# A sort, a convolution and a combine in one kernel: sort steps in halves around each turn, seven scatter groups per strip, fills moved to ScalarE

**Trace summary.** One profiled execution on the slowest core, in us unless ns is written; L12 is line 12 of the kernel. 1 busy time (PEld: TensorE's weight loads), 2 busy tenths in 40 slices (PEclk: granted clock), 3 DMA queues, 4 the chain that ended last, 5 costly groups with the idle time before them and its releaser, 6 DMA issues. The chain is left out here.

```text
span 10785.5 us, 111540 instructions
## 1 busy us (share of the span) xinstructions
PE 4563.0 (42%) x31813; PEld 2715.7 (25%) x31813; DVE 5474.9 (51%) x14162; ACT 3929.5 (36%) x9657; POOL 6184.6 (57%) x6259
## 2 busy tenths in 40 slices
PE   0011777777758997873222222223223223223000
PEld 0011555555544444541111111111111101101000
DVE  9987999999986775541121121121121112112487
ACT  0011888888854554332121111112112112112255
POOL 0000555555532224667777777777777777777675
PEclk9755999999978998876666666666666666666555
DMA  0000111111121223543222222222222222222366
GB/s 20 2 0 34 40 39 38 39 41 38 39 78 55 62 62 100 141 121 55 44 46 49 44 46 49 44 42 53 44 42 53 44 42 53 44 42 48 134 250 244
DMA packets 1326096, 663.81 MB, mean 62 GB/s; under 512 B 1058255, under 2 KB 1239100, under 8 KB 1320764
## 3 DMA queue, kind: packets, MB, share of 16 engines
q1 hardware_dynamic: 1142396, 576.49, 19.5%
q0 software_dynamic: 183104, 80.22, 5.7%
HBM read 344.86 MB, written 313.71 MB: 61 GB/s over the span
## 5 line engine op out<-in xcount | busy, mean ns | idle before, releaser
L1832 POOL DMA_INDIRECT gr_rec<-rec,gr_idx x4096 | 3954.2, 965 | 1248.8 <-issue 1248.0
L1853 PE MATMUL gr_p_h<-gr_tT,gr_w 128*128 128x512 f32 x1568 | 849.4, 696 | 3671.7 <-ACT gr_hT L1887 3638.7
L1972 DVE TENSOR_SCALAR gr_pen<-gr_same 128x64 f32<-128x64 f32 x64 | 13.7, 213 | 3170.6 <-DMA gr_rec<-rec,gr_idx 3170.6
L1853 PEld LDWEIGHTS gr_p_h<-gr_tT,gr_w 128*128 128x128 f32 x1568 | 347.6, 227 | 4154.9 <-ACT gr_hT L1887 3723.8
L544 POOL TENSOR_TENSOR at_sq<-at_qk 128x256 f32<-128x256 f32 x392 | 290.2, 740 | 1844.1 <-ACT at_qk L594 1843.9
L1900 ACT ACTIVATE gr_ee<-gr_dd 128x512 f32<-128x512 f32 x64 | 40.3, 629 | 3588.0 <-DVE gr_dd L1991 3588.0
L1858 PE MATMUL gr_p_y<-gr_hT,gr_w 128*128 128x512 f32 x1568 | 688.9, 592 | 0.0
L1952 DVE STREAM_TRANSPOSE gr_z<-gr_yb 128x2048 f32<-128x2048 f32 x98 | 226.5, 2311 | 902.8 <-issue 491.5
L1887 ACT ACTIVATE gr_hT<-gr_p_h,gr_b 128x512 f32<-128x512 f32 x784 | 517.6, 688 | 191.7 <-PE gr_p_h L1853 191.0
L2140 POOL DMA_INDIRECT cb_a<-scan,cb_idx x392 | 499.0, 1273 | 133.7 <-issue 122.4
L1340 POOL DMA_INDIRECT adst<-co_rec,co_idx x448 | 424.5, 948 | 223.3 <-issue 123.1
(11 more groups left out here) (358 smaller groups left out, 13212.1 us busy)
## 6 DMA issues: line engine op xcount, KB each, us to landing
y<-gr_z SPq DMA_DIRECT2D x392, 256.0 KB, 5.4
cb_y<-y SPq DMA_DIRECT2D x28, 3584.0 KB, 13.2
gr_rec<-rec,gr_idx POOLq DMA_INDIRECT x4096, 2.3
scan<-gr_out SPq DMA_DIRECT2D x64, 768.0 KB, 3.8
at_xs<-in_x_win SPq DMA_DIRECT2D x56, 448.0 KB, 3.8
x<-at_x SPq DMA_DIRECT2D x56, 448.0 KB, 4.2
ff_x<-x SPq DMA_DIRECT2D x56, 448.0 KB, 3.4
x<-ff_x SPq DMA_DIRECT2D x784, 32.0 KB
```

The costliest lines, as they stand in the source:

```text
L1832: nc.gpsimd.indirect_dma_start(out=rec[s][:, j, :], out_offset=None, in_=rec_dram, in_offset=bass.IndirectOffsetOnAxis(ap=idx[s][:, j:j + ...
L1853: nc.tensor.matmul(p_h[m % 4][:, :], w1[:, P * m:P * (m + 1)], tT[b.k][:, :], start=True, stop=True).then_inc(S["hp"], 1)
```

**Old kernel.**

| what | value |
|---|---|
| median of 3 runs | 10784.39 us (10778.33 to 10784.59) |
| the profiled execution's own time | 10787.32 us, span 10785.5 us |
| busy: PE, DVE, ACT, POOL | 42%, 51%, 36%, 57% of the span |
| stretch 0 to 500 us (sort) | DVE busy 466.43 us |
| stretch 500 to 1000 us (sort) | DVE busy 454.36 us |
| convolution's scatters, first and last start | 4175.6 and 4800.5 us |
| copy of a strip's records by ScalarE, starts of two strips in a row | 4511.15 and 4520.21 us |
| graph stage: first instruction, first gather of edges | 4812.24 and 4823.61 us |
| combine's gathers, first and last start | 10065.6 and 10707.4 us |
| combine's gathers, median and longest | 999 ns and 3100 ns |

**Task.**

```python
x = x + L0_conv(ln(x))          # 8x8 shifted windows, 8 heads, attention
t = t + L0_ffn(ln(t))           # top half of the tokens by score: gelu(sel @ w1) @ w2 times score, written back
x = x + L1_conv(ln(x), w)       # 3x3 convolution, activations and weights quantized to 2 bits
t = t + L1_ffn(ln(t), edges)    # below
# L1_ffn: graph attention over 524288 random edges and one loop per token
h = x @ W_gat                                     # 16 features: 4 heads x 4 experts
e = leaky_relu((h*att_src).sum(-1)[src] + (h*att_dst).sum(-1)[dst], 0.2)
alpha = segment_softmax(e, dst)
agg = segment_sum(h[src] * alpha, dst) + b_gat
scores = layernorm(agg).mean(heads)               # one score per expert
w = softmax of the top 2 scores
out = sum over 4 experts of w[expert] * (gelu(x @ W1 + b1) @ W2 + b2)
```

**Modification.** Four places change. In the sort, the steps just before and just after a turn are each issued in two parts (two min and two max instructions, each on half of the columns, as interleaved pieces), and chunks 0, 1, 4, 5 are flipped, turned and moved ahead of 2, 3, 6, 7. After a flip VectorE moves chunks 0, 1, 4, 5, 2, 6 and ScalarE the other two; otherwise VectorE moves chunk 5 and ScalarE seven. In the convolution the 896 tokens of a strip are handled as 7 groups of 128 in place of 8 rows of 112; the scatter takes its indices straight from the whole table, VectorE copies none, and x3's store has a semaphore and a place ahead of its own. In the graph stage the first indices are loaded ahead of the constants, and the extra gather of the head records comes behind the first 64. In the combine, ScalarE fills the tile, up to two blocks ahead, and the gathers read their indices from the whole table.

```diff
+            PARTS = ((0, 1, 4, 5), (2, 3, 6, 7))
+            FLIPPED, PLAIN = ((0, 1, 4, 5), (2, 6)), ((5,), ())
...
 # ScalarE, flip
-                        act.wait_ge(stepped.sem, s)
-                        for c in range(NCH):
+                        for r in range(2):
+                            act.wait_ge(stepped.sem, steps[r])
+                            for c in PARTS[r]:
...
 # ScalarE, turn
-                        for c in range(0, NCH, 2):
-                            act.wait_ge(turned.sem, t + c + 1)
+                        for n, c in enumerate(PARTS[0] + PARTS[1]):
+                            if c not in own[0] + own[1]:
+                                act.wait_ge(turned.sem, t + n + 1)
...
 # TensorE, turn
-                    pe.wait_ge(stepped.sem, s)
...
-                    for c in range(NCH):
-                        if f and t // NCH % 2 == 0:
-                            pe.wait_ge(scaled.sem, f - NCH + c + 1)
+                    for n, c in enumerate(PARTS[0] + PARTS[1]):
+                        if n % 4 == 0:
+                            pe.wait_ge(stepped.sem, steps[n // 4])
+                        if f:
+                            pe.wait_ge(scaled.sem, f - NCH + n + 1)
...
+                def halves(tile, d, part):
+
+                    if d == 2048:
+                        cols = tile[:, :].rearrange("p (two half i) -> p two half i", two=2, half=2)
+                        return cols[:, 0, part, :], cols[:, 1, part, :]
+                    if d == 1:
+                        cols = tile[:, :].rearrange("p (quad half g two) -> p quad half g two", quad=2, half=2, two=2)
+                        return cols[:, :, part, :, 0], cols[:, :, part, :, 1]
+                    cols = tile[:, :].rearrange("p (quad half g two i) -> p quad half g two i", quad=2, half=2, two=2, i=d)
+                    return cols[:, :, part, :, 0, :], cols[:, :, part, :, 1, :]
...
 # VectorE, a step beside a turn
+                            for r in range(2):
+                                if behind:
+                                    _, m, t, _, _ = at[n - 1]
+                                    for c in own[r]:
+                                        v.wait_ge(turned.sem, t + (PARTS[0] + PARTS[1]).index(c) + 1)
+                                        done.done_by(nc.vector.tensor_copy(a[:, 512 * c:512 * c + 512], banks[c][:, :]))
+                                    byact = 4 * (r + 1) - sum(len(o) for o in own[:r + 1])
+                                    if m + byact:
+                                        v.wait_ge(moved.sem, m + byact)
+                                    v.wait_ge(done.sem, done.n)
+                                elif r == 0:
+                                    v.wait_ge(done.sem, s)
+                                (lo, hi), (blo, bhi) = halves(a, d, r), halves(b, d, r)
+                                done.done_by(nc.vector.tensor_tensor(blo, lo, hi, ALU.min))
+                                done.done_by(nc.vector.tensor_tensor(bhi, lo, hi, ALU.max))
...
 # convolution, SyncE
+                        p.wait("x3", -1, 2)
+                        sp.sem_inc(S["passed"], 1)
+                        dst = x3_dram.rearrange("(y x) c -> x y c", x=W)[:, bass.ds((p.t - 1) * ROWS, ROWS), :]
+                        sp.dma_start(dst, x3[s][:, :, :]).then_inc(S[f"x_out{s}"], 16)
                         p.wait("rec", -1)
                         p.wait("tT", -1, 2)
...
+                        dst = recs_dram.rearrange("(g p) c -> p g c", p=P)[:, bass.ds((p.t - 1) * GROUPS, GROUPS), :]
+                        sp.dma_start(dst, rec[s][:, :, :]).then_inc(S[f"out{s}"], 16)
+                        full = GROUPS // 2
+                        top, low = (token_row(nc, p.t - 1, h) * W for h in range(2))
+                        for row, q in ((top, 0), (low + P // 2, full + 1)):
+                            dst = rec_dram[row:row + full * P, :].rearrange("(g p) c -> p g c", p=P)
+                            sp.dma_start(dst, rec[s][:, q:q + full, :]).then_inc(S[f"out{s}"], 16)
+                        for row, lo in ((top + full * P, 0), (low, P // 2)):
+                            sp.dma_start(rec_dram[row:row + P // 2, :], rec[s][lo:lo + P // 2, full, :]).then_inc(S[f"out{s}"], 16)
...
 # convolution, TensorE
-                        for r in range(ROWS):
-                            mm = nc.tensor.matmul(p_r[:, r, :], tT[s][:, r, :], wcat[:, :], start=True, stop=True)
+                        tokens = tT[s][:, :, :].rearrange("p r x -> p (r x)")
+                        for q in range(GROUPS):
+                            mm = nc.tensor.matmul(p_r[:, q, :], tokens[:, P * q:P * q + P], wcat[:, :], start=True, stop=True)
...
 # convolution, GpSimd
-                        for r in range(ROWS):
-                            nc.gpsimd.indirect_dma_start(out=adst_dram, out_offset=bass.IndirectOffsetOnAxis(ap=idx[s][:, r:r + 1], axis=0),
-                                                         in_=rec[s][:, r, FEAT + GH:REC], in_offset=None, bounds_check=E - 1,
+                        for q in range(GROUPS):
+                            g = (p.t - 1) * GROUPS + q
+                            nc.gpsimd.indirect_dma_start(out=adst_dram, out_offset=bass.IndirectOffsetOnAxis(ap=first[:, g:g + 1], axis=0),
+                                                         in_=rec[s][:, q, FEAT + GH:REC], in_offset=None, bounds_check=E - 1,
...
 # convolution, VectorE
-                        p.wait_lot("out", -2, CONV_OUT)
+                        p.wait_lot("x_out", -2, 16)
...
-                        p.wait_lot("sc", -2, ROWS * 16)
-                        nc.vector.tensor_copy(idx[s][:, :], first[:, bass.ds(p.t * ROWS, ROWS)]).then_inc(S["idx"], 1)
...
 # graph stage, SyncE, ahead of everything
+                sp.dma_start(idx[0][:, :], src_dram.rearrange("(p e) -> p e", p=P)[:, 0:CH]).then_inc(S["ix0"], 16)
                 sp.wait_ge(S["set"], 1)
...
 # combine, GpSimd
-                        p.wait("f", -2, NF)
-                        p.wait_lot("ga", -2, FB * 16)
-                        pool.sem_inc(S["passed"], 1)
-
-                        nc.gpsimd.tensor_copy(a[s][:, :, :], low[:, :, :])
-                        nc.gpsimd.tensor_copy(idx[s][:, :], end[:, bass.ds(p.t * FB, FB)]).then_inc(copied, 1)
-                        pool.wait_ge(copied, p.t + 1)
+                        p.wait("fill", 0)
                         pool.sem_inc(S["passed"], 1)
                         for j in range(FB):
+                            n = p.t * FB + j
                             nc.gpsimd.indirect_dma_start(out=a[s][:, j, :], out_offset=None, in_=scan_dram,
-                                                         in_offset=bass.IndirectOffsetOnAxis(ap=idx[s][:, j:j + 1], axis=0),
+                                                         in_offset=bass.IndirectOffsetOnAxis(ap=end[:, n:n + 1], axis=0),
...
 # combine, ScalarE
+                for i in range(2):
+                    nc.scalar.activation(a[i][:, :, :], low[:, :, :], ACT.Copy).then_inc(S["fill"], 1)
...
+                        if p.has(3):
+                            nc.scalar.activation(a[p.slot(1)][:, :, :], low[:, :, :], ACT.Copy).then_inc(S["fill"], 1)
```

More of the change, by code:

```diff
@@ L183, in sort_edges @@
         with nc.Block() as block:
-            at, s, m, t, f = [], 7, 0, 0, 0
-            for item in plan:
-                at.append((s, m, t, f))
+            PARTS = ((0, 1, 4, 5), (2, 3, 6, 7))
+            FLIPPED, PLAIN = ((0, 1, 4, 5), (2, 6)), ((5,), ())
+            at, s, m, t, f, last = [], 7, 0, 0, 0, None
+            for n, item in enumerate(plan):
                 if item[0] == "stage":
-                    s += 2
+                    own, behind = ((), ()), n > 0 and plan[n - 1][0] == "turn"
+                    if behind:
+                        own = FLIPPED if plan[n - 2][0] == "flip" else PLAIN
+                    split = behind or (n + 1 < len(plan) and plan[n + 1][0] != "stage")
+                    at.append((s, split, own, behind))
+                    first_half = s + len(own[0]) + 2
+                    last = (first_half, first_half + len(own[1]) + 2) if split else (s + 2, s + 2)
+                    s = last[1]
                 elif item[0] == "flip":
+                    at.append((last, f))
                     f += NCH
                 else:
-                    t, m, s = t + NCH, m + NCH // 2, s + NCH // 2
+                    own = FLIPPED if plan[n - 1][0] == "flip" else PLAIN
+                    at.append((last, m, t, f if plan[n - 1][0] == "flip" else 0, own))
+                    t, m = t + NCH, m + NCH - len(own[0]) - len(own[1])
             end = s
@@ L212, in _ @@
                 act.wait_ge(loaded, 64)
-                for item, (s, m, t, f) in zip(plan, at):
+                for item, place in zip(plan, at):
                     if item[0] == "flip":
                         _, a, b, k = item
```

(82 more changed lines are left out.)

4 lines of the change are left out of this document (1 added, 3 removed).

**Outcome.** The kernel now needs 1.8% less time.

| what | before | after |
|---|---|---|
| median, in one comparison | 10781.72 us (10778.33 to 10784.59) | 10590.77 us (10589.03 to 10594.31) |
| profiled span | 10785.5 us | 10590.6 us |

The ratio is 0.9823, with a 95% interval of 0.9806 to 0.9840: 191 us less. The prediction was 10616 us, with a range of 10565 to 10675 us.

What follows compares the result with a forecast made beforehand. The prediction took four successive stages, each alone on the path, with VectorE limiting the sort and GpSimd pacing the graph stage; 56 + 95 + 9 + 8 = 168 us off 10784 gave 10616 us, range 10565 to 10675 us.

Steps and rivals of the forecast that it cites:

- Convolution, forecast 95 us: Convolution: both VectorE waits go and scatters fall to 7, so a strip takes 9.5 us, not 11.2: 1.7 x 56 = 95 us.
- the time of a strip: Convolution: 8.6 us for GpSimd, raised to 9.5 us because scatters with a moving index offset may need somewhat longer issue.
- TensorE's strips at 9.1 us: Convolution: TensorE's good strips took 9.1 us, set beside GpSimd's 8.6 us when choosing 9.5 us a strip.
- Sort, forecast 56 us: Sort: steps in halves let VectorE and TensorE overlap around turns, saving 4 us in each of 14 turns, 56 us.
- two gains of 2.3 us: Sort, each turn: TensorE starts 2.3 us earlier, and the next step's first half (2.3 us) runs beside the second part's turning.
- somewhat less after a flip: Sort: the gain of about 4.3 us a turn shrinks somewhat after a flip, where VectorE moves six chunks; no separate size given.
- Graph stage, forecast 9 us: Graph stage: gathers start about 9 us earlier and GpSimd paces them to the end, saving 9 us.
- The way in which the time could have ended higher: Graph stage: each of 4096 gathers 0.05 us slower gives 205 us back, about 10820 us; slower by over 0.2% had chance 0.02.
- Combine, forecast 8 us: Combine: removing the fill and index copy between gathers saves 1.4 us a block, 20 us over 14 blocks, of which 8 taken.
- these 12 us: Combine: the cut from 20 to 8 us, for gathers up to 3.1 us held by transfers and a possible moving-offset cost.

**Why the total was right and three of its terms were not.**

The kernel went from 10781.7 to 10590.8 us. The main cause is the convolution, 116.8 of the 194.9 us between the profiled spans. Two things made it, each shown by a run that undid it alone:

- VectorE no longer waits for scatters and stores of two strips before. With eight scatters a strip and no such waits the first to the last scatter took 558.2 us where it took 624.9 us with them: 66.7 us. In the kernel before, those waits passed through VectorE, TensorE and ScalarE to GpSimd, which stood 75.5 us for records. The run without the waits has 2.7 us of this.
- Seven scatters in place of eight took away the remaining 50.1 us (558.2 to 508.1 us). GpSimd issues one scatter every 1.275 us, 392 of them in 500 us.

The two depend on each other: with the waits left in, seven scatters gained 41.4 us (624.9 to 583.5 us) and removing the waits after that 75.4 us. Of the waits, the one for scatters costs more: put back alone it made the stretch 39.5 us longer and the kernel 10624.2 us; the one for the stores, put back alone, made the stretch 16.4 us longer and the kernel 10616.5 us.

Point by point:

- **Convolution, forecast 95 us, measured 117 us.** The mechanism was right: both waits go, and GpSimd is the pace. The step that failed is the time of a strip, 9.5 us where 508.1 / 56 = 9.07 us was measured. The forecast had GpSimd's own time at 8.6 us, TensorE's strips at 9.1 us, and went to 9.5 us because an index taken from a moving offset might take longer to issue. It does not: with a fixed index tile a scatter took 976 ns and with the moving offset 975 ns, and the eight-row scatters kept their spacing of 1.245 us. GpSimd's own time was 0.3 us more than forecast, 7 x 1.275 = 8.9 us: the time between two scatters is 0.30 us, not the 0.275 us that the forecast took, and a scatter of 128 rows takes 972 ns in the median where one of 112 took 942 ns.
- **TensorE was no rival pace.** That its 9.1 us stand so near the measured 9.07 us is chance: GpSimd waited only 4.3 us for records in the stretch from 4135 to 4640 us. The convolution's matmuls fell from a mean of 415 to 370 ns, and the mean granted clock over the scatters' stretch rose from 0.79 to 0.90. With the late store put back they stayed at 370 ns and the stretch was still 16.4 us longer; with the wait for scatters put back they took 405 ns. So the matmuls' time does not set the stretch. What raised the clock was not tried.
- **Sort, forecast 56 us, measured 46 us.** The mechanism was right: in both kinds of turn VectorE stands idle less. The forecast counted two gains of 2.3 us for each turn, which add up to 4.6 us though it wrote 4.3 us, and took 4 us for all 14. The last six turns without a flip became 3.9 us shorter on average (the first of them went from 16.11 to 11.47 us). The step that failed is "somewhat less after a flip": the last six flipped turns became only 2.6 us shorter on average (the first of them went from 16.09 to 13.80 us), and 1.4 us too little in seven turns is the 10 us that are missing. There VectorE moves six chunks where it moved four, and it is then the pace: busy 13.21 of 13.75 us. When ScalarE took one of the six, in a single run, that turn fell to 13.2 us, but the whole sort became only 2.4 us shorter.
- **Graph stage, forecast 9 us, measured 11 us.** The last scatter to the first gather of edges went from 23.1 to 11.8 us; 1.8 us of this is the gather of the head records, which stood ahead of the first gather of edges and now comes later. The 4096 gathers took 5201 us before and 5203 us after. The way in which the time could have ended higher, each of these gathers 0.05 us slower, did not come: the mean stayed at 965 ns.
- **Combine, forecast 8 us, measured 22 us.** The sum had 20 us from a gap of 1.4 us in each of 14 blocks, and took 12 us off, because gathers of up to 3.1 us looked held by transfers and the moving offset might add to each. Taking off these 12 us is the step that failed. The gap was read rightly: at the 13 borders that lie between gathers, the time from the end of one gather to the start of the next fell from 1.76 us (once 2.06 us) to 0.30 us, 19.2 us in all. The other gaps grew by only 1.7 us together, and the gathers themselves took 4.3 us less (499.0 to 494.7 us), for which no run here shows a cause. The long gathers are held mostly by VectorE's additions of 128 x 1792: with these halved and every transfer kept, the gathers' mean fell from 1262 to 1133 ns and the kernel took 10544.8 us. There are 84 of these additions in the kernel before and after, so they hold about as much in both.

The forecast of 10616 us was 25 us too high, inside a range that is 110 us wide. Luck has a part in that: 22 us too little for the convolution and 14 us too little for the combine stood against 10 us too much for the sort.

On the long gathers of the combine: the Trainium skill, page "SBUF — State Buffer", section "Who interferes with whom", says that a VectorE instruction with two inputs in SBUF contends with a GpSimd instruction that reads SBUF. This trace agrees: a gather that started 0.14 us into an addition of 2.02 us took 2.75 us where 1.00 us is usual, and all 71 gathers that started during such an addition ended 0.86 to 0.88 us after its end. The same section infers from an earlier probe that such an addition does not hold up the descriptors of transfers issued by GpSimd; for indirect gathers the measurement here differs, and it decides.

**What to carry to other kernels.**

When several engines go round a ring of buffers, the engine with the fixed cost per piece sets the pace only if no other waits on it from two rounds back; look for waits whose owner is not the bottleneck but whose delay arrives there as a gap, and take them out together with a cut in the number of pieces, since each gains more with the other. A removed gap on the pacing engine can count in full, as 19 us did here, so do not take anything off for a shared limit that the trace does not show. What stretches a single long instruction is found by what runs over it in the timeline, and by what ends just before it ends, not by the average traffic of the stage. When work is shared out around a turn or a transpose, count each engine's busy time over the turn, and then look at the next turn too: one move less for VectorE gained 0.6 us in the turn shown and only 2.4 us over 14 turns.

**What the runs showed of the hardware.**

- An indirect scatter issued by GpSimd takes 942 ns for 112 rows and 972 ns for 128 in the median, with 0.30 us between two in either case. Sixteen rows more cost 30 ns, one instruction less saves 1.245 us.
- Its index may come from an offset that moves with the loop at no cost in spacing: 1.275 us in the convolution, with scatters of 975 ns where a fixed index tile gave 976 ns, and 1.30 us in the combine, where a fixed index tile had 1.30 us too. In the combine a register move of 29 ns appears for each, and it does not show between them.
- A VectorE instruction with two tensor inputs holds up a gather that starts while it runs. Over additions of 128 x 1792 (2.02 us) all 71 such gathers ended 0.86 to 0.88 us after the addition's end, and took 1.75 to 2.8 us in place of 1.00 us. The 38 gathers that started during a reduction, which has one input, took no more than 1.00 us.
- Runs of scaled additions of 128 x 128 (0.34 us each, started 0.27 us apart) hold a gather only sometimes. Of 65 gathers that started in such a run and met no wide addition, 52 took 1.0 us, 6 took 1.08 to 1.16 us, and 7 took 1.80 to 2.84 us. Why some are held through the run and most are not was not tried.
